# A fused selective-scan kernel: input products of a block together, one projection ahead of a wait, block 3's decays early, direction 1's preparation two units later

## The chip, the cores and the metric

The kernel runs on the 8 cores of one Trainium2 chip. Each core computes two of the sixteen sequences with the same program and no exchange between cores. The metric is the device time in microseconds of the slowest core. Three runs before the change gave 109.2, 108.44 and 108.38 us, median 108.44 us.

## The reference

Images are cut into 36 patches, projected to 192 channels, and joined with a class token and 77 text tokens, so a sequence has 114 tokens. After a layer norm comes a bidirectional selective scan (Mamba), then a small attention block with a gate. The part that this change touches is the scan:

```python
def step(h, inp):
    u_t, dt_t, B_t, C_t = inp
    dA = jnp.exp(dt_t[..., None] * A)
    h = h * dA + dt_t[..., None] * B_t[:, None, :] * u_t[..., None]
    y = jnp.einsum('bdn,bn->bd', h, C_t)
    return (h, y)
...
x_dbl = jnp.einsum('bdl,cd->bcl', xc, x_proj_w)
dt = jax.nn.softplus(jnp.einsum('brl,dr->bdl', dt_r, dt_w) + dt_b[None, :, None])
y = _selective_scan(xc, dt, A, Bm, Cm, D)
return y * jax.nn.silu(z)
...
out_r = _one_direction(xz[:, :, ::-1], conv1d_w_b, conv1d_bias_b, ...)
out = out_f + out_r[:, :, ::-1]
```

There are 384 inner channels (3 tiles of 128 partitions), 16 states, and two directions with weights of their own.

## The kernel before, in words

The scan is cut into 24 blocks (12 for direction 0, then 12 for direction 1) and each block into two units, one for each sequence: 48 units in all. A block is one group of 4 states of one channel tile; a unit has 4 states x 114 tokens = 456 columns on 128 partitions. Each unit passes through five engines:

- **ScalarE (ACT)** makes the decays of a block, `exp(dt * A)`, four instructions (`decay`, line L410, tile `dA`). Its program is one fixed list over the blocks; `ACT_AT` says after which block's decays each other job stands. These jobs prepare direction 1 (Silu with its two table loads, copies of rows, Abs, Exp, Copy, Ln), scale the skip terms (`dx`, L428), fold a weight (`woutc`, L506), copy the gate (`zT`, L517), and copy the transposed inputs (`turned`, L522) out of PSUM.
- **TensorE (PE)** makes the input products `dt*B*u` of a unit in PSUM. For a block there are two parts: `inputs_first(m)` writes one half of each unit, `inputs_second(m)` the other half, and the second may only start once the first has landed. In the rows these are `ps<-D,early`, four matmul instructions a part. PE also sums the weighed states into the output (`add_first(m)`, `add_second(m)`: `ps<-c,hc`, eight instructions each), does direction 1's projections (`x_proj`, `dt_proj`, `turn_b`), the gate projection (`ps<-win,cenA`), the transposes of direction 1's `dtu` (L1098), and fillers on a constant tile (`ps<-warm`). `PE_AT` says in which loop pass each stands.
- **VectorE (DVE)** runs the recurrence: one `TENSOR_TENSOR_SCAN` per unit (L683, tile `hs`). A scan waits for its block's decays, for its input products, and for the buffer of states six units back. Between scans DVE also prepares direction 1's step size: `s1` in two pieces (L703), `s2` (L708, `spr<-spw,spr`), and for each of the three channel tiles `dt` (L715) and `dtu` (L719). `DVE_AT` says after which scan each stands.
- **GpSimd (POOL)** multiplies the states of a block by C (`weigh`, L357, `hc<-hs,cbc`, two units in one instruction; the last four in single units) and makes the diagonal B tiles (`spread`, L343, `D<-eye,bT`). `POOL_AT` says after which blocks the spreads of direction 1 stand. The weigh of the block that holds the unit of `s2` or of a `dt` first waits for that piece of DVE work (for `dt`, until `dtu` is done too).
- **SyncE** moves C through DRAM to spread it over the partitions.

PE's loop pass `m` of before runs: `inputs_second(m)`, `add_second(m-3)`, fillers, the wait for scans up to unit 2m-1 (semaphore `hs`), `inputs_first(m+1)`, projections or transposes if their pass has come, `add_first(m-2)`, which waits for POOL's weigh of block m-2. So the second part of a block's products stands behind a wait for POOL.

Direction 1 can begin (block 12, unit 24) once `dt`, `dtu`, the transposes, the copies on ACT and the products have followed one another for each of its three channel tiles (blocks 12, 13, 14).

Of the kernel before, what the change touches and what calls it, by code (L numbers as in the profile page):

```python
# [13 lines left out]
ACT = mybir.ActivationFunctionType  # L14
# [21 lines left out]
EPS = 1e-5  # L36
TINY = 2.0 ** -126
NDA, NHB = 6, 3
ROW, PITCH = 240, 256
TURNED = UNITS - 2 * DK  # L40
ON_DVE = UNITS - 2
# [5 lines left out]

PE_AT = {'var': 8, 'gate': (9, 11), 'x_proj': 5, 'dt_proj': 6, 'dt_last': 7, 'dtu': (10, 11, 12), 'skip': (15, 20)}  # L50
ACT_AT = {'var': 9, 'gate': (11, 15), 'silu': 5, 'rows': 6, 'first': 7, 'exp': 8, 'log': 9, 'turned': (11, 13, 14), 'dx': (11, 15), 'woutc': 15}
DVE_AT = {'s1': (15, 16), 's2': 17, 'dt': (19, 21, 23)}
POOL_AT = (5, 6, 11, 15)
SPREAD0 = (0, 2, 4)
FILL = {1: 1, 2: 1}
LAST_FILL = 2
END_FILL = 1
PRO_FILL = (1, 2, 0, 2, 2)
LOOP_FILL = {8: 6, 11: 6}
CONV_PE = 2  # L60
XC_ORDER = (2, 0, 1)
CONV_POOL = 2
# [4 lines left out]
def fusion_block(nc, pat_in, wtok_in, c96_in, txt_in, win_in, c128_in, wdt_in, wout_in, wqk_in, wv_in, wp_in, wg2_in,  # L67
                 qc_in, mask_in, back_in, out, c_rows):
    ctx = ExitStack()
    with ctx:  # L70
# [154 lines left out]
        def turned_bank(i):  # L225

            return bank(PREP, 128, B * 128, 256 * (i % 2))
# [8 lines left out]
        def flat(x):  # L236
            return x.rearrange("p a n -> p (a n)")
# [152 lines left out]
        def _(ac):  # L390
# [73 lines left out]
            ac.wait_ge(s["turn"], 2)  # L464
            ac.activation(dtuT[:, 0, 1, :], bank(TURN, 128, B * 128), ACT.Copy).then_inc(s["dT1"], 1)
            decay(1, range(2, STATES))
            ac.wait_ge(s["turn"], 3)
            ac.activation(dtuT[:, 0, 2, :], bank(TURN, 128, B * 128, 256), ACT.Copy).then_inc(s["dT2"], 1)
            for m in range(2, BLOCKS):
                decay(m)  # L470
                if m == ACT_AT["silu"]:

                    ac.preload_act_table(ACT.Silu)
                    ac.wait_ge(s["cv1"], CONV_POOL)
                    for i in range(CONV_POOL):
                        ac.activation(xc[:, 1, i, :], bank(PREP, 128, NT, i * NT), ACT.Silu, bias=cb[:, 1, i:i + 1])\
                          .then_inc(s["xcs"], 1)
                    ac.wait_ge(s["tap"], 5)
                    ac.activation(xc[:, 1, CONV_POOL, :], tap[:, 0, :], ACT.Silu,
                                  bias=cb[:, 1, CONV_POOL:CONV_POOL + 1]).then_inc(s["xcs"], 1)  # L480
                    ac.preload_act_table_set(SETS)
                if m == ACT_AT["rows"]:
                    ac.wait_ge(s["xp"], 2)
                    ac.activation(rows[0:NX, 1, :, 0:HALF], lanes(bank(TURN, NX)), ACT.Copy).then_inc(s["rows1"], 1)
                if m == ACT_AT["first"]:
                    ac.wait_ge(s["bt"], 2 * B)
                    ac.activation(bT[:, 1, :], bank(TURN, 128, B * NS), ACT.Copy).then_inc(s["bT1"], 1)
                    ac.wait_ge(s["dtp"], DK + 2)
                    ac.wait_ge(s["s2"], DK)
                    ac.activation(flat(spe[:, 0:2, :]), bank(PREP, 128, 2 * NT), ACT.Abs).then_inc(s["xabs"], 1)  # L490
                if m == ACT_AT["exp"]:
                    ac.wait_ge(s["dtp"], DK + 3)
                    ac.activation(spe[:, 2, :], bank(TURN), ACT.Abs).then_inc(s["xabs"], 1)
                    ac.wait_ge(s["xabs"], DK + 2)
                    ac.activation(flat(spe[:]), flat(spe[:]), ACT.Exp, scale=-1.0).then_inc(s["xexp"], 1)
                if m == ACT_AT["log"]:
                    ac.wait_ge(s["xexp"], DK + 1)
                    ac.wait_ge(s["dtv"], DK)
                    ac.activation(flat(spw[:]), flat(spe[:]), ACT.Copy, bias=1.0).then_inc(s["w"], 1)
                    ac.activation(flat(spl[:]), flat(spe[:]), ACT.Ln, bias=one[:]).then_inc(s["xlog"], 1)  # L500
                if m in ACT_AT["dx"]:
                    skip_term(ACT_AT["dx"].index(m))
                if m == ACT_AT["woutc"]:
                    ac.wait_ge(s["wmean"], 3)
                    for k in range(DK):
                        ac.activation(woutc[:, k, :, 0:CP], wout[:, k, :].rearrange("p (m c) -> p m c", c=CP),  # L506
                                      ACT.Identity, bias=wmean[:, 1, k:k + 1]).then_inc(s["woutc"], 1)
                if m == ACT_AT["var"]:
                    ac.wait_ge(s["varT"], 1)
                    ac.activation(rstdT[:], bank(PREP, T, B), ACT.Ln, bias=eps[0:T]).then_inc(s["lnT"], 1)  # L510
                    ac.wait_ge(s["lnT"], 1)
                    ac.activation(rstdT[:], rstdT[:], ACT.Exp, scale=-0.5).then_inc(s["rstdT"], 1)
                if m in ACT_AT["gate"]:
                    b = ACT_AT["gate"].index(m)
                    ac.wait_ge(s["rstdT"], 1)
                    ac.wait_ge(s["zp"], b + 1)
                    ac.activation(zT[:, b, :], gate_bank(b), ACT.Copy, scale=rstdT[:, b:b + 1]).then_inc(s["zc"], 1)  # L517
                if m in ACT_AT["turned"]:

                    i = ACT_AT["turned"].index(m)  # L520
                    ac.wait_ge(s["turn"], DK + i + 1)
                    ac.activation(dtuT[:, 1, i, :], turned_bank(i), ACT.Copy).then_inc(s["dTd"], 1)  # L522
            ac.preload_act_table(ACT.Silu)
            ac.wait_ge(s["zc"], B)
            ac.activation(flat(zT[:]), flat(zT[:]), ACT.Silu).then_inc(s["zs"], 1)
# [63 lines left out]
        def _(ve):  # L589
# [83 lines left out]
            def scan(k):  # L673
                d, q, i, b = unit_of(k)
                m = block_at(k)
                ve.wait_ge(s["dA"], STATES * (m + 1))
                ve.wait_ge(s["bu"], k + 1)
                if k >= 2 * NHB:
                    ve.wait_ge(s["hc"], times(k - 2 * NHB))
                o, a, b_ = slot(hs, k), dA[:, d, m % PERDIR % NDA, b * UNIT:(b + 1) * UNIT], bu(k)  # L680
                if d:
                    o, a, b_ = o[:, ::-1], a[:, ::-1], b_[:, ::-1]
                ve.tensor_tensor_scan(o, a, b_, 0.0, op0=ALU.mult, op1=ALU.add).then_inc(s["hs"], 1)  # L683
# [159 lines left out]
        def _(pe):  # L843
# [94 lines left out]
            def inputs_second(m):  # L938

                pe.wait_ge(s["bu_half"], 2 * m + 2)  # L940
                half_input(2 * m, 1)
                half_input(2 * m + 1, 0).then_inc(s["bu"], 2)
# [105 lines left out]
            pe.wait_ge(s["s1"], DK)  # L1048
            pe.wait_ge(s["xabs"], DK)

            for m in range(BLOCKS):
                if m:
                    inputs_second(m)
                    if m >= 3:
                        add_second(m - 3)
                    if m == 1:
                        keep_warm(FILL[1], Y[1])
                        pe.wait_ge(s["dtuv"], DK)
                        turn_u(2, TURN, 256).then_inc(s["turn"], 1)
                        conv(1, 1, PREP, NT, 8, (2,))  # L1060
                    if m == 2:
                        conv(1, 1, PREP, NT, 8, (3,)).then_inc(s["cv1"], 1)
                        keep_warm(FILL[2], Y[1])
                    if m != PE_AT["var"]:
                        stay_warm(LOOP_FILL.get(m, 0))
                    pe.wait_ge(s["hs"], 2 * m)
                if m + 1 < BLOCKS:
                    inputs_first(m + 1)
                if m == PE_AT["dt_proj"]:
                    pe.wait_ge(s["rows1"], 1)  # L1070
                    turn_b(1)
                    for i in range(2):
                        dt_proj(1, i, bank(PREP, 128, NT, i * NT))
# [7 lines left out]
                for b in range(B):  # L1081
                    if m == PE_AT["gate"][b]:
# [3 lines left out]
                        else:  # L1086
                            pe.wait_ge(s["zc"], b)
                        gate_proj(b)
                if m in PE_AT["dtu"]:

                    i = PE_AT["dtu"].index(m)
                    if i == 0:
                        pe.wait_ge(s["lnT"], 1)
                    if i == 2:
                        pe.wait_ge(s["dTd"], 1)
                    pe.wait_ge(s["dtuv"], DK + i + 1)
                    for b in range(B):
                        last = pe.transpose(turned_bank(i)[:, 128 * b:128 * (b + 1)],  # L1098
                                            dtu[:, i, 2 * b:2 * b + 2, :].rearrange("p h c -> p (h c)"), ident)
                    last.then_inc(s["turn"], 1)  # L1100
                if 2 <= m < BLOCKS - 1:
                    add_first(m - 2)
                if m == PE_AT["x_proj"]:
                    pe.wait_ge(s["dT1"], 1)
                    x_proj(1, TURN)
            pe.wait_ge(s["ysum"], TURNED // 2)
            for k in range(TURNED, UNITS):
                if k < ON_DVE:
# [193 lines left out]
```

## Time and profile before

| | before |
|---|---|
| profiled execution, us | 108.4 |
| its span on the slowest core, us | 106.6 (cores 105.4 to 106.6) |
| median of three runs, us | 108.44 |
| PE busy | 91.7 us (86%) |
| DVE busy | 78.2 us (73%) |
| ACT busy | 73.7 us (69%) |
| POOL busy | 64.3 us (60%) |

A row of the timeline gives the start in us from the span's beginning, the time the group took, the engine, the line, the operation, what it writes and reads by the program's names with their sizes, how many instructions were merged into the row, and in brackets how long the engine stood idle before it and what released it. A group row of the page gives busy time, mean time in ns of one, and idle time. In the windows view each row is a stretch, and for each engine the busy us and the number of instructions in it. Instructions of one engine overlap a little in their records, so twelve scans of 1.08 us each start about 1.01 us apart.

### The profile page before, as it was taken

The numbers are of one execution on the slowest core, as the hardware profiler recorded it, in microseconds if no ns is written. First come the engines' busy times: TensorE is split into PE (matmuls) and PEld (weight loads), VectorE is DVE, ScalarE is ACT, GpSimd is POOL, SyncE is SP. The second block draws the span as 40 slices with busy tenths as digits, with TensorE's granted clock in tenths as the row PEclk, the third lists the DMA queues.
The fourth block names the chain that finished last, engine by engine and source line by source line (L and its number), as shares of the span: only waits on it lengthen the run. The fifth ranks groups of instructions, "written<-read, shape, count | busy, mean of one in ns | idle before, by whom it ended". The sixth has DMA issues, their size and how long they took to land.

```text
span 106.6 us, 2321 instructions; the slowest of 8 cores (105.4 to 106.6 us)
## 1 busy us (share of the span) xinstructions
PE 91.7 (86%) x856; PEld 63.8 (60%) x856; DVE 78.2 (73%) x137; ACT 73.7 (69%) x184; POOL 64.3 (60%) x62
## 2 busy tenths in 40 slices
PE   5998779989899799998999878877988789999790
PEld 2357665555448566775576656645756477868480
DVE  0001269599999995989999999998999952468721
ACT  4000477779599999999997999999980012775640
POOL 8500961430199999996666999999999900400000
PEclk9999999999999999999999999999999999999999
DMA  2989950019850000067700000000000000000002
GB/s 76 206 215 275 177 119 24 20 14 142 331 222 4 0 6 0 5 103 298 306 3 0 0 6 0 0 6 0 0 0 6 0 0 0 0 6 0 0 6 69
DMA packets 3420, 7.05 MB, mean 66 GB/s; under 512 B 1248, under 2 KB 2275, under 8 KB 3152
## 3 DMA queue, kind: packets, MB, share of 16 engines
q1 hardware_dynamic: 3296, 6.81, 23.5%
q8 instruction: 7, 0.11, 0.4%
q10 hardware_dynamic: 112, 0.09, 0.3%
q14 instruction: 5, 0.04, 0.1%
HBM read 6.68 MB, written 0.21 MB: 65 GB/s over the span
## 4 chain that ended last, share of the span: by engine, by line
PE 61%; DVE 18%; ACT 7%; POOL 7%; issue 5%; DVEq 0%; POOLq 0%; ACTq 0%
PE ps L845 58%; DVE hs L683 10%; POOL hc L357 6%; ACT dA L410 2%; ACT spl L419 1%; ACT spe L417 1%; DVE prob L824 1%; PE ps L1098 1%; DVE xin L614 1%; DVE spr L708 1%; ACT spe L415 1%; DVE nmax L795 1%; DVE zT L732 1%; POOL warm L295 1%; PE ps L1118 0%
## 5 line engine op out<-in xcount | busy, mean ns | idle before, releaser
L683 DVE TENSOR_TENSOR_SCAN hs<-dA,ps 128x456 f32<-128x456 f32 x48 | 49.3, 1084 | 2.2 <-ACT dA L410 1.4
L357 POOL TENSOR_TENSOR hc<-hs,cbc 128x912 f32<-128x912 f32 (+1 forms) x25 | 45.2, 1832 | 3.9 <-DVE dtu L719 2.8
L410 ACT ACTIVATE dA<-dt,negA 128x226 f32<-128x226 f32 x96 | 37.2, 471 | 1.1 <-DVE dt L715 0.5
L845 PE MATMUL ps<-D,early 57*128 57x228 f32 x192 | 30.3, 392 | 3.6 <-DVE hs L683 2.4
L845 PE MATMUL ps<-c,hc 64*114 64x64 f32 (+1 forms) x360 | 21.1, 226 | 3.7 <-POOL hc L357 3.2
L845 PEld LDWEIGHTS ps<-c,hc 64*114 64x114 f32 (+1 forms) x360 | 17.0, 132 | 11.4 <-POOL hc L357 7.7
L845 PEld LDWEIGHTS ps<-D,early 57*128 57x128 f32 x192 | 14.5, 186 | 8.0 <-DVE hs L683 4.9
L343 POOL TENSOR_TENSOR D<-eye,bT 128x456 f32<-128x456 f32 x8 | 7.7, 960 | 7.8 <-DVE dtu L670 6.2
L845 PE MATMUL ps<-warm 128*128 128x512 bf16 (+1 forms) x38 | 11.0, 421 | 1.3 <-POOL warm L295 1.3
L437 ACT ACTIVATE sq<-cenA 96x228 f32<-96x228 f32 x2 | 0.7, 385 | 9.5 <-DVE cenA L608 9.5
L845 PEld LDWEIGHTS ps<-warm 128*128 128x128 bf16 x38 | 3.7, 116 | 5.8 <-issue 4.2
L318 POOL TENSOR_TENSOR D<-c 128x512 f32<-128x512 f32 x3 | 3.1, 1037 | 6.5 <-DMA c<-in_c 6.5
L845 PE MATMUL ps<-xin,D 128*128 128x228 f32 (+3 forms) x24 | 5.8, 365 | 0.6 <-DVE xin L614 0.6
L593 DVE TENSOR_TENSOR hT<-c 96x4 f32<-96x4 f32 x1 | 0.2, 161 | 7.1 <-DMA c<-in_c 7.1
L385 POOL TENSOR_TENSOR xnO<-cenA,rstd 96x456 f32<-96x456 f32 x1 | 1.1, 1150 | 6.7 <-ACT rstd L395 6.7
L533 ACT ACTIVATE zs<-ps 128x342 f32<-128x342 f32 x1 | 0.5, 458 | 6.7 <-PE ps L1118 6.7
L845 PEld LDWEIGHTS ps<-xin,D 128*128 128x128 f32 x24 | 4.1, 189 | 1.5 <-issue 1.5
L845 PE MATMUL ps<-cenA,wqk 96*128 96x228 f32 (+2 forms) x16 | 3.7, 362 | 0.0
L845 PE MATMUL ps<-cenA,win 96*128 96x228 f32 x12 | 2.7, 362 | 0.6 <-DVE cenA L608 0.6
L845 PE MATMUL ps<-rows,wdt 13*128 13x228 f32 x12 | 3.1, 373 | 0.0
L845 PE MATMUL ps<-win,cenA 96*114 96x384 f32 x8 | 3.1, 509 | 0.0
L744 DVE TENSOR_TENSOR tap<-ps,rstd 32x228 f32<-32x228 f32 (+2 forms) x3 | 1.2, 385 | 2.6 <-ACT rstd L395 2.1
(169 smaller groups left out, 134.1 us busy)
## 6 DMA issues: line engine op xcount, KB each, us to landing
cbc<-c_rows SPq DMA_DIRECT2D x2, 1368.0 KB, 10.2
cbc<-c_rows SPq DMA_DIRECT2D x2, 456.0 KB, 6.1
early<-in_wtok SPq DMA_DIRECT2D x2, 288.0 KB, 4.4
win<-in_win SPq DMA_DIRECT2D x2, 288.0 KB, 6.9
wqk<-in_wqk SPq DMA_DIRECT2D x1, 312.0 KB
wout<-in_wout SPq DMA_DIRECT2D x1, 288.0 KB, 6.5
c<-in_c SPq DMA_DIRECT2D x1, 262.0 KB, 6.7
early<-in_pat SPq DMA_DIRECT2D x1, 216.0 KB, 3.0
```

Of the source, the lines that this page charges most:

```text
L295: gp.memset(warm[:], 0.0).then_inc(s["warm"], 1)
L318: gp.tensor_tensor(dst, ident.rearrange("p (o n) -> p o n", o=1).to_broadcast([128, n, 128]), src.rearrange("p (a o) -> p a o", o=1).to_br ...
L343: gp.tensor_tensor(diag_b(d)[:, q], eye[:].rearrange("p (x y c) -> p x y c", x=1, y=1) .to_broadcast([128, B, STATES, HALF]), b_cols[:, :, ...
L357: gp.tensor_tensor(o.rearrange("p (b n t) -> p b n t", b=n, t=T), x.rearrange("p (b n t) -> p b n t", b=n, t=T), c, ALU.mult).then_inc(s[" ...
L385: gp.tensor_tensor(xnO[0:CP, :, :], cenO[0:CP, :, :], rstd[0:CP, :].rearrange("p (o n) -> p o n", o=1).to_broadcast([CP, CK, NT]), ALU.mult)\
L410: ac.activation(dst[:, n, :, lo:hi], bt(dt[:, d, i, :])[:, :, lo:hi], ACT.Exp, scale=negA[:, d, i, q * STATES + n:q * STATES + n + 1]).the ...
L415: ac.activation(spe[:, i, :], bank(DT_BANK[i]), ACT.Abs).then_inc(s["xabs"], 1)
L417: ac.activation(spe[:, i, :], spe[:, i, :], ACT.Exp, scale=-1.0).then_inc(s["xexp"], 1)
L419: ac.activation(spl[:, i, :], spe[:, i, :], ACT.Ln, bias=one[:]).then_inc(s["xlog"], 1)
L683: ve.tensor_tensor_scan(o, a, b_, 0.0, op0=ALU.mult, op1=ALU.add).then_inc(s["hs"], 1)
L744: ve.tensor_tensor(scaled[p0:p1, j, :], ps[p0:p1, PROJ[j], 0:NT], r[p0:p1, :], ALU.mult)\
L845: return pe.matmul(o, w, x, start=start, stop=stop, **kw)
```

## The change

The constants move direction 1's `s1`, `s2` and `dt` each two units later on DVE, the matching jobs one block later on ACT and PE, and POOL's third spread of direction 1 from after block 11 to after block 8. On ACT, the decays of block 3 are made ahead of the copy of the last transposed input tile (and so ahead of block 2's); the `w` copy goes one block ahead of the logarithm; the third turned copy goes into the middle of block 14's decays. On PE, both parts of a block's input products are issued in the pass before (`inputs_first(m+1)`, `add_second(m-3)`, `inputs_second(m+1)`), `x_proj` goes ahead of the wait for the scans in pass 5, and in passes 11, 12 and 13 the order is `add_second`, transposes, `add_first`, six fillers, and only then the products of block m+1.

```diff
+DECAYS = (0, 1, 3, 2) + tuple(range(4, BLOCKS))
...
-PE_AT = {'var': 8, 'gate': (9, 11), 'x_proj': 5, 'dt_proj': 6, 'dt_last': 7, 'dtu': (10, 11, 12), 'skip': (15, 20)}
-ACT_AT = {'var': 9, 'gate': (11, 15), 'silu': 5, 'rows': 6, 'first': 7, 'exp': 8, 'log': 9, 'turned': (11, 13, 14), 'dx': (11, 15), 'woutc': 15}
-DVE_AT = {'s1': (15, 16), 's2': 17, 'dt': (19, 21, 23)}
-POOL_AT = (5, 6, 11, 15)
+PE_AT = {'var': 9, 'gate': (10, 14), 'x_proj': 5, 'dt_proj': 6, 'dt_last': 7, 'dtu': (11, 12, 13), 'skip': (17, 20)}
+ACT_AT = {'var': 10, 'gate': (11, 15), 'silu': 5, 'rows': 6, 'first': 7, 'exp': 8, 'w': 9, 'log': 10, 'turned': (11, 13, 14), 'dx': (15, 17),
+          'woutc': 15}
+DVE_AT = {'s1': (17, 18), 's2': 19, 'dt': (21, 23, 25)}
+POOL_AT = (5, 6, 8, 15)
...
-LOOP_FILL = {8: 6, 11: 6}
+LOOP_FILL = {9: 6, 11: 6, 12: 6, 13: 6}
...
             decay(1, range(2, STATES))
+            decay(DECAYS[2])
             ac.wait_ge(s["turn"], 3)
             ac.activation(dtuT[:, 0, 2, :], bank(TURN, 128, B * 128, 256), ACT.Copy).then_inc(s["dT2"], 1)
-            for m in range(2, BLOCKS):
-                decay(m)
+            def turned_copy(i):
+
+                ac.wait_ge(s["turn"], DK + i + 1)
+                ac.activation(dtuT[:, 1, i, :], turned_bank(i), ACT.Copy).then_inc(s["dTd"], 1)
+
+            for m in DECAYS[3:]:
+                if m == ACT_AT["turned"][2]:
+                    decay(m, range(0, 2))
+                    turned_copy(2)
+                    decay(m, range(2, STATES))
+                else:
+                    decay(m)
...
-                ve.wait_ge(s["dA"], STATES * (m + 1))
+                ve.wait_ge(s["dA"], STATES * (DECAYS.index(m) + 1))
...
             for m in range(BLOCKS):
                 if m:
-                    inputs_second(m)
-                    if m >= 3:
-                        add_second(m - 3)
...
-                    if m != PE_AT["var"]:
-                        stay_warm(LOOP_FILL.get(m, 0))
+                    if m == PE_AT["x_proj"]:
+                        pe.wait_ge(s["dT1"], 1)
+                        x_proj(1, TURN)
                     pe.wait_ge(s["hs"], 2 * m)
+                late = m in PE_AT["dtu"]
+                if late:
+                    add_second(m - 3)
+                    turn_back(PE_AT["dtu"].index(m))
+                    add_first(m - 2)
+                    stay_warm(LOOP_FILL[m])
                 if m + 1 < BLOCKS:
                     inputs_first(m + 1)
+                if m >= 3 and not late:
+                    add_second(m - 3)
+                if m + 1 < BLOCKS:
+                    inputs_second(m + 1)
...
-                if 2 <= m < BLOCKS - 1:
+                if 2 <= m < BLOCKS - 1 and not late:
                     add_first(m - 2)
-                if m == PE_AT["x_proj"]:
-                    pe.wait_ge(s["dT1"], 1)
-                    x_proj(1, TURN)
```

`turn_back(i)` holds the waits and transposes that stood in the loop before (wait for `dtuv`, two transposes, `turn`).

## Rows read from the trace of the kernel before

**Rows 1.** Windows, columns: PE, PEld, DVE, ACT, POOL busy; PEclk, DMA share, GB/s.

```profile
29.90:49.10 19.20, 17.71 (x209) 12.65 (x209) 17.18 (x19) 19.08 (x45) 19.17 (x12) 1.00 0.17 43
...
58.80:84.00 25.20, 20.43 (x298) 14.91 (x297) 24.64 (x25) 20.71 (x50) 25.20 (x17) 1.00 0.01 2
```

**Rows 2.** Timeline of VectorE, 40 to 60 us.

```profile
41.23 2.10 DVE L683 TENSOR_TENSOR_SCAN hs<-dA,ps 128x456 f32<-128x456 f32 x2 [1.37 <-ACT dA L410]
...
48.90 0.95 DVE L708 SCALAR_TENSOR_TENSOR spr<-spw,spr 128x684 f32<-128x684 f32 x1
...
51.77 0.53 DVE L715 TENSOR_TENSOR dt<-spl,spr 128x228 f32<-128x228 f32 x1
...
57.55 0.53 DVE L715 TENSOR_TENSOR dt<-spl,spr 128x228 f32<-128x228 f32 x1
...
58.43 2.09 DVE L683 TENSOR_TENSOR_SCAN hs<-dA,ps 128x456 f32<-128x456 f32 x2
```

**Rows 3.** Timeline of GpSimd, 44 to 64 us.

```profile
47.14 1.97 POOL L357 TENSOR_TENSOR hc<-hs,cbc 128x912 f32<-128x912 f32 x1
50.07 1.97 POOL L357 TENSOR_TENSOR hc<-hs,cbc 128x912 f32<-128x912 f32 x1 [0.96 <-DVE spr L708]
...
61.58 3.91 POOL L357 TENSOR_TENSOR hc<-hs,cbc 128x912 f32<-128x912 f32 x2
```

**Rows 4.** Timeline of all engines, 21.9 to 25 us, direction 0's preparation.

```profile
21.67 0.99 POOL L343 TENSOR_TENSOR D<-eye,bT 128x456 f32<-128x456 f32 x1 [1.63 <-DVE bT L642]
...
22.25 0.66 DVE L659 SCALAR_TENSOR_TENSOR spr<-spw,spr 128x228 f32<-128x228 f32 x1
...
24.72 0.39 DVE L659 SCALAR_TENSOR_TENSOR spr<-spw,spr 128x228 f32<-128x228 f32 x1
```

**Rows 5.** Timeline of ScalarE, 28 to 48 us.

```profile
29.43 0.38 ACT L468 ACTIVATE early<-ps 128x256 f32<-128x256 f32 x1 [1.35 <-PE ps L911]
29.71 6.08 ACT L410 ACTIVATE dA<-dt,negA 128x226 f32<-128x226 f32 x16
...
37.80 0.48 ACT L479 ACTIVATE xc<-tap,c 128x228 f32<-128x228 f32 x1
...
39.59 1.61 ACT L410 ACTIVATE dA<-dt,negA 128x226 f32<-128x226 f32 x4
...
42.92 0.54 ACT L490 ACTIVATE spe<-ps 128x456 f32<-128x456 f32 x1
```

**Rows 6.** Timeline of TensorE, 38.9 to 43.4 us.

```profile
39.06 1.35 PE L845 MATMUL ps<-xc,c 128*44 128x228 f32 x6
...
41.91 0.73 PE L845 MATMUL ps<-rows,wdt 13*128 13x228 f32 x3
```

**Rows 7.** Timeline of TensorE, 27.5 to 31 us.

```profile
29.96 1.38 PE L845 MATMUL ps<-D,early 57*128 57x228 f32 x8 [0.18 <-ACT early L468]
```

**Rows 8.** Timeline of TensorE, 52.5 to 60.5 us.

```profile
52.88 0.41 PE L1098 MATMUL ps<-c,dtu 128*128 128x128 f32 x2 [0.23 <-DVE dtu L719]
53.22 0.44 PE L845 MATMUL ps<-c,hc 64*114 64x64 f32 x8
...
54.26 0.51 PE L845 MATMUL ps<-warm 128*128 128x128 bf16 x6
...
55.38 1.55 PE L845 MATMUL ps<-win,cenA 96*114 96x384 f32 x4
```

**Rows 9.** Timeline of ScalarE, 57 to 66 us.

```profile
58.12 1.61 ACT L410 ACTIVATE dA<-dt,negA 128x226 f32<-128x226 f32 x4 [0.55 <-DVE dt L715]
...
61.39 1.23 ACT L428 ACTIVATE spe<-xc,c 128x228 f32<-128x228 f32 x3
```

**Rows 10.** Timeline of VectorE, 72 to 86.6 us.

```profile
73.24 10.11 DVE L683 TENSOR_TENSOR_SCAN hs<-dA,ps 128x456 f32<-128x456 f32 x10 [0.45 <-PE ps L845]
83.27 1.94 DVE L727 TENSOR_TENSOR hc<-hs,cbc 128x456 f32<-128x456 f32 x2
```

**Rows 11.** Timeline of GpSimd, 79 to 86 us.

```profile
77.95 6.12 POOL L357 TENSOR_TENSOR hc<-hs,cbc 128x912 f32<-128x912 f32 x5
```

More of the change, by code:

```diff
@@ L495, in _ @@
                     ac.activation(flat(spe[:]), flat(spe[:]), ACT.Exp, scale=-1.0).then_inc(s["xexp"], 1)
+                if m == ACT_AT["w"]:
+                    ac.wait_ge(s["xexp"], DK + 1)
+                    ac.activation(flat(spw[:]), flat(spe[:]), ACT.Copy, bias=1.0).then_inc(s["w"], 1)
                 if m == ACT_AT["log"]:
-                    ac.wait_ge(s["xexp"], DK + 1)
                     ac.wait_ge(s["dtv"], DK)
-                    ac.activation(flat(spw[:]), flat(spe[:]), ACT.Copy, bias=1.0).then_inc(s["w"], 1)
                     ac.activation(flat(spl[:]), flat(spe[:]), ACT.Ln, bias=one[:]).then_inc(s["xlog"], 1)
@@ L517, in _ @@
                     ac.activation(zT[:, b, :], gate_bank(b), ACT.Copy, scale=rstdT[:, b:b + 1]).then_inc(s["zc"], 1)
[L518 to L522, printed above, removed]
+                if m in ACT_AT["turned"][0:2]:
+                    turned_copy(ACT_AT["turned"].index(m))
             ac.preload_act_table(ACT.Silu)
@@ L1049, in _, with turn_back @@
             pe.wait_ge(s["xabs"], DK)
+            def turn_back(i):
+                if i == 0:
+                    pe.wait_ge(s["lnT"], 1)
+                if i == 2:
+                    pe.wait_ge(s["dTd"], 1)
+                pe.wait_ge(s["dtuv"], DK + i + 1)
+                for b in range(B):
+                    last = pe.transpose(turned_bank(i)[:, 128 * b:128 * (b + 1)],
+                                        dtu[:, i, 2 * b:2 * b + 2, :].rearrange("p h c -> p (h c)"), ident)
+                last.then_inc(s["turn"], 1)
             for m in range(BLOCKS):
                 if m:
-                    inputs_second(m)
-                    if m >= 3:
-                        add_second(m - 3)
                     if m == 1:
@@ L1088, in _ @@
                         gate_proj(b)
[L1089 to L1100, printed above, removed]
-                if 2 <= m < BLOCKS - 1:
+                if 2 <= m < BLOCKS - 1 and not late:
                     add_first(m - 2)
-                if m == PE_AT["x_proj"]:
-                    pe.wait_ge(s["dT1"], 1)
-                    x_proj(1, TURN)
             pe.wait_ge(s["ysum"], TURNED // 2)
```

## The prediction

> **What bounds the kernel now.** I read the windows first, then VectorE's timeline with its releasers, then GpSimd's beside it. In the loop (28 to 84 us) DVE scans almost without a break: 24.64 of 25.20 us in the second window [rows 1]. Ten scans take 10.11 us, 1.01 each [rows 10]. Its idle time is small: 1.37 us ahead of block 6, where ACT's decays are late behind two table loads [rows 2, 5], 0.45 us ahead of unit 38, where the products are late behind a wait for POOL [rows 10], and three pieces of 0.1 to 0.4. The reader should see next that POOL has no slack either: busy 19.17 of 19.20 us, then 25.20 of 25.20 [rows 1]. Between the two windows it stands idle only where it is told to wait for DVE: 0.96 ahead of 50.07 [rows 3]. So DVE may be made earlier only as far as it doesn't need POOL.
>
> **A link between the two that no semaphore shows.** `spr<-spw,spr` on 228 elements took 0.39 us at 24.72 with POOL idle, and 0.66 at 22.25, where POOL's spread ran until 22.66: it ended 0.25 after POOL [rows 4]. `s2` (684 elements) began at 48.90 and ended at 49.85, 0.74 after POOL's 49.11; `dt` began at 51.77 and ended at 52.30, 0.26 after POOL's 52.04 [rows 2, 3]. Three times the elements, three times the rest after POOL's end: as if the stream had not moved before it. I take that: a DVE instruction that reads two SBUF tiles stands still while a POOL instruction runs. Before, the waits written into POOL keep the cost at 0.1 to 0.3 us each. By the other reading, that both go on slowly, 0.41 us of overlap cost 0.27, so a third of the work gets done in it.
> The Trainium skill's page "SBUF — State Buffer" (Who interferes with whom) says that a VectorE instruction with two SBUF inputs and a GpSimd instruction that reads SBUF exclude one another, and that the later one is blocked for the other's whole length. By it the sum is the one below; by the slow-sharing reading of the same rows it would be 0.9 us lower, 108.4.
>
> **The change, part by part.**
> *Block 3's decays early.* They fill ACT's 1.35 us of idle time [rows 5]. Four decays cost 4 x 0.375 = 1.50; the copy of the third tile starts about 0.05 later, so block 2 has its products and decays just before scan 4 wants them: no cost. ACT is 1.46 us earlier from then on: Silu ends at 36.82 (38.28 - 1.46), block 6's decays at 39.74 (41.20 - 1.46).
> *Products together, x_proj ahead of the wait.* PE finishes block 5's products and an add at 37.39, x_proj takes 1.3 to 38.7 (1.35 with its tail) [rows 6], then two parts and an add between them, 1.4 [rows 7], so block 6 scans from 40.15 instead of 41.23. Block 8's decays stand behind Abs, which waits for dt_proj: PE gets to 42.36 with it instead of 42.64 [rows 6], Abs starts at 42.40 instead of 42.92 [rows 5], the decays end at 44.43, and scan 16 starts 0.25 late at 44.46. With four scans of 1.01, 0.1 for block 9's decays and the two pieces of `s1`, 0.85 (684 elements in all, an estimate from the 0.74 above with a start for each), DVE comes to `s2` at 49.46. No work is added to DVE; its gain up to here is about 1.3 us.
> *s2, two units later.* POOL isn't faster: same work, full since 29.9, weigh of block 7 until 49.11 [rows 1, 3]. Before, the weigh of block 8 then waited for `s2`; now only block 9's does, and block 8's starts at 49.07 and runs to 51.03. DVE arrives at 49.46, inside it, and `s2` ends at 51.03 + 0.73 = 51.76. Scan 20 starts at 51.68. Before it started at 52.65, behind a `dt` with `dtu` (0.88) that now comes later: of 1.3 us gained, 0.1 is left. This holds for any arrival between 49.1 and 51.
> *The third spread after block 8.* It follows `s2` (51.76 to 52.7), then the weigh of block 9 (to 54.62). DVE comes to its first `dt` at 53.70 and is held to 54.62: it ends at 54.87, a loss of 0.92 where before it was 0.28. The next two `dt` go in step with POOL as before, 2.89 apart (57.55 less 51.77, halved) [rows 2]: the third ends at 60.64. Before it ended at 58.08; two scans explain 2.02 of it, 0.55 is loss.
> *Late passes 11 to 13.* Per tile, from the end of `dtu`: 0.15, transposes 0.4, an add 0.4, fillers 0.5, both parts 1.38 [rows 7, 8], 0.11 to DVE, 2.8 us. Before, these had one block more of time and the products were never late. Now DVE has 2.9 for tile 0 (no stall); for tile 1 the copy stands behind block 13's decays, which wait for the second `dt`: 0.3 late; for tile 2 only two scans cover it: copy at 61.81 to 62.17, behind that fillers to 62.53 and parts to 63.9, scan 28 at 64.01 instead of 63.3, 0.7 late. Hidden if the cover holds: 0; at most each path in full with its filler: 1.8.
> *ACT behind it.* Block 14's decays end at 62.9, block 15's 1.5 later; skip terms 1.13 [rows 9] and `woutc`, also three instructions, about 1.05 follow as before; `zT` waits for the gate product, now in pass 14 (1.55 us of PE [rows 8]), to 66.64, and block 16's decays end at 68.70, where scan 32 wants them at 68.06: 0.65 late. The moved skip terms cost 0.1 ahead of scan 36. The moved fillers and variance lie in PE's idle time.
> *What is won back.* Products no longer wait for POOL in their own pass: the 0.45 at unit 38 [rows 10] goes, and with it a gap of 0.1 ahead of unit 30. At the end, before, the two weighs on DVE started at 83.27 but POOL ran to 84.07 (77.95 + 6.12) [rows 10, 11]; they ended 1.13 after it. Now POOL's last block of work starts at 61.32 instead of 61.58 [rows 3], carries no spread ahead of it, waits 1.1 for scans, and ends near 84.95; the last scan ends at 85.0. So DVE's end is 86.1 against 85.20.
>
> **Sum at DVE's end:** +0.55 (port, less what ACT and PE gained), +0.3 +0.7 +0.65 +0.1 (late chains), -0.55 (stalls won back), -0.8 (the wait at the end): +0.95, taken as +0.9. Behind it PE's adds, projections and attention are unchanged. The profiled execution took 108.4 (span 106.6), and the median is 108.44: **109.3 us**.
>
> **Rivals.**
> *1. The port costs nothing.* If SBUF reads didn't exclude one another, `s2` would end at 50.32, and the third `dt` at 58.2 instead of 60.64. With the same late chains the last scan starts 0.75 earlier than before and its weighs meet no POOL work (-0.8 again): 106.9. For it: DVE's stalls of 1.37 and more do go. Against: four rows with one rest. It would also come if DVE reached `s2` before 49.07, but 0.4 us are lacking, and then `dtu` would meet a spread that nothing holds back.
> *2. The late chains stay hidden,* as they were before: -1.75 at scan 47, but POOL, full from 61.3, ends near 83.8 and holds the last weighs, so only about -1.2: 108.1.
> *3. POOL's next instruction goes first.* The spread that waits at 51.03 takes the port ahead of `s2`, another 0.95; `dt` then loses less, net +0.3, and with late chains at their bound (1.8 instead of 1.0 for the products) the end is at +2.0: 110.4. The cast at the end of the loop started in the record at POOL's turn while DVE worked, which speaks against it. It decides if scan 20 starts after 52.3.
>
> **How the numbers follow.** My forecast (108.7 to 109.9) 0.40, rival 1 0.23, rival 2 0.19, rival 3 0.18. No change can be told from 1% of 108.44, 107.36 to 109.52. Faster: rival 1, 0.23. Slower: rival 3 and about two fifths of the forecast, 0.34. The same: 0.43. The range reaches from rival 1 to just short of rival 3, 106.9 to 110.2; the forecast's own is 108.7 to 109.9.
>
> **What would show it.** `s2` with about 2.3 us instead of 0.95 and the first `dt` with about 1.2 instead of 0.53; block 6's scans without the 1.37 stall; DVE idle ahead of scans 26, 28 (by PE) and 32 (by ACT), none at 38; POOL without a gap from 49 until about 54.6. Wrong if `s2` keeps under 1.1 us, or if scan 28 follows scan 27 at once.

## The result and the profile after

The changed kernel took 117.05 us (median of four runs, 116.3 to 117.84) against 108.82 for the kernel before beside it: a ratio of 1.075, interval [1.067, 1.082]. It is 7.5% slower, where I had forecast 109.3 us. The list of cores of its profiled run (116.3 us) tells where to look:

```profile
core 0: 107.2 us, clock 1.000
core 1: 107.0 us, clock 1.000
core 2: 112.2 us, clock 0.939
core 3: 114.4 us, clock 0.925
core 4: 112.2 us, clock 0.939
core 5: 107.2 us, clock 1.000
core 6: 114.3 us, clock 0.925
core 7: 107.4 us, clock 1.000
```

Four cores kept TensorE's full clock and took 107.0 to 107.4 us; four lost it for a while and took 112.2 to 114.4. Before, no core of the profiled run was under 0.998, and the spans were 105.4 to 106.6. In the four runs of the changed kernel 4, 6, 7 and 7 of the 8 cores lost clock. So there are two differences: about 1 us on every core, and 5 to 7 us more on a core whose clock falls. The time is that of the slowest core, so the second decides. Now and then a program on all cores runs some per cent longer, with a lower clock on the cores of one die, whatever the kernel; the ratios in this text leave such runs out.

**The 1 us.** Timeline of VectorE on core 0, at full clock throughout (columns as before):

```profile
48.95 3.04 DVE L719 SCALAR_TENSOR_TENSOR spr<-spw,spr 128x684 f32<-128x684 f32 x1
51.91 2.08 DVE L694 TENSOR_TENSOR_SCAN hs<-dA,ps 128x456 f32<-128x456 f32 x2
53.92 0.51 DVE L726 TENSOR_TENSOR dt<-spl,spr 128x228 f32<-128x228 f32 x1
...
59.68 0.51 DVE L726 TENSOR_TENSOR dt<-spl,spr 128x228 f32<-128x228 f32 x1
...
60.78 2.10 DVE L694 TENSOR_TENSOR_SCAN hs<-dA,ps 128x456 f32<-128x456 f32 x2 [0.16 <-ACT dA L412]
63.52 4.09 DVE L694 TENSOR_TENSOR_SCAN hs<-dA,ps 128x456 f32<-128x456 f32 x4 [0.65 <-ACT dA L412]
68.23 2.10 DVE L694 TENSOR_TENSOR_SCAN hs<-dA,ps 128x456 f32<-128x456 f32 x2 [0.62 <-ACT dA L412]
```

and of GpSimd on the same core:

```profile
46.43 3.92 POOL L359 TENSOR_TENSOR hc<-hs,cbc 128x912 f32<-128x912 f32 x2
50.28 0.98 POOL L345 TENSOR_TENSOR D<-eye,bT 128x456 f32<-128x456 f32 x1
52.22 1.96 POOL L359 TENSOR_TENSOR hc<-hs,cbc 128x912 f32<-128x912 f32 x1 [0.96 <-DVE spr L719]
```

`s2`, 0.95 us before [rows 2], takes 3.04. It is issued at 48.95 and ends at 51.99, 0.73 after the spread's end at 51.26: it stood still under the weigh of block 8 and then under the spread as well. The three `dt` cost what they did. Scans 26, 28 and 32 start 0.16, 0.65 and 0.62 late, and the gap of 0.45 ahead of scan 38 [rows 10] is gone. For scans 26 and 28 the brackets name ACT's decays, but these had long ended: those of block 14 at 62.44, while its products on TensorE ended at 63.42, 0.10 before scan 28. What came last there are the products; at scan 32 it is the decays, which ended at 68.20.

**The 5 to 7 us.** TensorE on core 3, timeline of the same stretch:

```profile
52.59 0.44 PE L856 MATMUL ps<-c,hc 64*114 64x64 f32 x8
54.76 0.49 PE L856 MATMUL ps<-c,hc 64*114 64x64 f32 x8 [1.73 <-DVE hs L694]
55.71 0.66 PE L1070 MATMUL ps<-c,dtu 128*128 128x128 f32 x2 [0.47 <-DVE dtu L730]
...
57.67 2.36 PE L856 MATMUL ps<-D,early 57*128 57x228 f32 x8
```

and the windows of that core (PE, PEld, DVE, ACT, POOL busy; PEclk, DMA share, GB/s):

```profile
50.00:55.00 5.00, 3.27 (x36) 1.94 (x34) 5.00 (x4) 2.63 (x8) 3.92 (x3) 1.00 0.24 99
55.00:72.00 17.00, 16.25 (x113) 10.62 (x109) 10.75 (x15) 9.40 (x25) 8.12 (x5) 0.50 0.00 1
72.00:84.00 12.00, 9.90 (x146) 7.96 (x146) 10.16 (x11) 10.64 (x29) 10.70 (x7) 1.00 0.01 1
```

While `s2` stood still, scans 20 and 21 were late, and TensorE, at the head of pass 11, had nothing to do for 1.73 us (a hole, from here on), then 0.47 more until `dtu`. Behind the hole the granted clock falls from 1.00 to 0.50 (the lower of its two levels, 1.2 GHz) and comes back after 17 us. On cores 3 and 6 the fall came 0.1 to 0.3 us behind the hole's end and lasted 17.1 us; on cores 2 and 4 it came 2.0 and 2.6 us behind it and lasted 13.7. This is the time in which direction 1's input products are made with nothing to spare: both parts of a block take 2.36 us at the low level, on core 0 1.41. VectorE waits for them, directly or through ACT:

```profile
60.13 2.10 DVE L694 TENSOR_TENSOR_SCAN hs<-dA,ps 128x456 f32<-128x456 f32 x2 [1.67 <-PE ps L856]
...
64.82 2.10 DVE L694 TENSOR_TENSOR_SCAN hs<-dA,ps 128x456 f32<-128x456 f32 x2 [1.88 <-PE ps L856]
69.52 4.15 DVE L694 TENSOR_TENSOR_SCAN hs<-dA,ps 128x456 f32<-128x456 f32 x4 [2.60 <-issue]
75.47 3.09 DVE L694 TENSOR_TENSOR_SCAN hs<-dA,ps 128x456 f32<-128x456 f32 x3 [1.80 <-ACT dA L412]
```

Together 7.95 us ahead of scans 24, 26, 28 and 32, against 1.43 on core 0: 6.5 of the 7.2 us between the two spans. (The other 0.7 came before: core 3 began its first scan at 26.46, core 0 at 25.77.) Ahead of scan 28, where the bracket names nobody, the products ended 0.11 us before it; ahead of scan 32 ACT's decays are late, because the copy of the gate before them had stood 2.77 us waiting for TensorE. The hole was the same on all eight cores (1.71 to 1.74 us); the clock fell behind it on four. The Trainium skill's page "TensorE: Matmul & The Clock Gate" (HAM oscillation — how this bites in real kernels) describes this fall as a matter of waits between bursts of matmuls. The rows agree that it comes behind a wait, but of eight cores with the same wait only four lost the clock.

### The profile page after: what moved, and what is told of

The parts are those of the page before. It is cut to its first block, busy times and chain, and to the rows that moved or that the text cites. A ratio compares the mean times of both kernels' runs of the same rounds, so it can differ in the third digit from the quotient of the medians.

```text
span 114.4 us, 2346 instructions; the slowest of 8 cores (107.0 to 114.4 us)
## 1 busy us (share of the span) xinstructions
PE 99.6 (87%) x868; PEld 70.6 (62%) x868; DVE 79.7 (70%) x137; ACT 74.3 (65%) x184; POOL 64.6 (56%) x62
## 3 DMA queue, kind: packets, MB, share of 16 engines
q1 hardware_dynamic: 3296, 6.81, 21.9%
## 4 chain that ended last, share of the span: by engine, by line
PE 59%; DVE 15%; ACT 11%; POOL 8%; issue 5%; DVEq 0%; POOLq 0%; ACTq 0%
PE ps L856 56%; POOL hc L359 7%; DVE hs L694 6%; ACT dA L412 5%; DVE spr L719 3%; PE ps L1070 2%; ACT spl L421 1%; ACT spe L419 1%; DVE prob L835 1%; DVE xin L625 1%; ACT spe L417 1%; DVE nmax L806 1%; DVE zT L743 0%; ACT spe L503 0%; POOL warm L297 0%
## 5 line engine op out<-in xcount | busy, mean ns | idle before, releaser
L856 PE MATMUL ps<-D,early 57*128 57x228 f32 x192 | 34.5, 442 | 4.5 <-DVE hs L694 2.9
L856 PEld LDWEIGHTS ps<-c,hc 64*114 64x114 f32 (+1 forms) x360 | 19.1, 142 | 8.6 <-issue 2.8
L856 PE MATMUL ps<-c,hc 64*114 64x64 f32 (+1 forms) x360 | 21.9, 236 | 2.6 <-DVE hs L694 2.1
L856 PEld LDWEIGHTS ps<-D,early 57*128 57x128 f32 x192 | 16.4, 207 | 11.6 <-DVE hs L694 5.3
L856 PE MATMUL ps<-warm 128*128 128x512 bf16 (+1 forms) x50 | 13.0, 405 | 1.3 <-POOL warm L297 1.3
L856 PEld LDWEIGHTS ps<-warm 128*128 128x128 bf16 x50 | 5.1, 125 | 6.1 <-issue 4.2
L475 ACT ACTIVATE early<-ps 128x256 f32<-128x256 f32 x3 | 1.2, 384 | 6.8 <-PE ps L1070 6.8
L531 ACT ACTIVATE zT<-ps,rstdT 114x384 f32<-114x384 f32 x2 | 1.2, 582 | 3.4 <-PE ps L856 3.4
```

The source lines that it names most:

```text
L856: return pe.matmul(o, w, x, start=start, stop=stop, **kw)
```

## The experiments

The theories: **clock**, the hole that `s2` opens on TensorE costs the 5 to 7 us through the clock; **port**, `s2` is long because VectorE and GpSimd exclude one another; and against the first **order**, the late order of passes 11 to 13 is at fault by itself.

### Filling the hole

```diff
+                    if m == 11:
+                        stay_warm(18)
                     pe.wait_ge(s["hs"], 2 * m)
```

> The changed kernel with 18 more fillers on TensorE in pass 11, ahead of its wait for the scans, where it stood idle for 1.72 us before add_second(8). Theory (clock): the 7 us on the slow cores come from TensorE's clock falling to 0.5 after this hole. With the hole filled every core keeps a clock near 1.00 and a span near those of the cores that kept it in the changed kernel (107.0 to 107.4), so 109.2 to 109.6, about 1% over the kernel before. Rival (order): the late order of passes 11 to 13 leaves TensorE too little work whether the hole is filled or not; then some cores still show 0.92 to 0.94 and the time stays at 115 to 118.

Measured: 109.79 us, ratio 1.010 [1.006, 1.014], clock 1.000 on every core of the profiled run, spans 106.8 to 108.0. TensorE on core 0:

```profile
52.76 1.18 PE L856 MATMUL ps<-warm 128*128 128x128 bf16 x18
54.55 0.44 PE L856 MATMUL ps<-c,hc 64*114 64x64 f32 x8 [0.62 <-DVE hs L694]
...
70.90 0.66 PE L856 MATMUL ps<-D,early 57*128 57x228 f32 x4 [1.09 <-DVE hs L694]
```

Of the changed kernel's 7.5%, 6.5 were the clock: 18 fillers in a hole of 1.72 us give them back, and nothing of the order was touched. Order falls as the cause of the 5 to 7 us. The fillers don't keep the clock always: in two of the nine runs (113.5 and 114.93 us) the four cores of one die showed 0.845 to 0.970, and in two of the sixteen runs of the kernel before beside it (112.0 and 112.79 us) four cores and one lost clock too. Nor does the length of a hole alone decide: one of 1.09 us stands at 69.81 to 70.90 on core 0, in a later stretch of the loop, one of 1.08 to 1.10 on each of the other cores, and in the profiled run no clock fell behind any of them. `s2` still took 3.06 us. This is the kernel to compare the others with.

### The third spread back after block 11

```diff
-POOL_AT = (5, 6, 8, 15)
+POOL_AT = (5, 6, 11, 15)
```

> The changed kernel with the third spread of direction 1 back after block 11 (as before the change); nothing else. Theory (port): s2 is held by weigh of block 8 and by the spread behind it (3.04 us). Without the spread there it ends about 0.95 earlier (about 2.1 us), TensorE's hole in pass 11 shrinks from 1.72 to about 0.8 us, undisturbed cores gain about 0.9 by the third dt, lose it again to the spread that now lies ahead of block 12's work on GpSimd, end at 106.3 to 107.3; fewer cores or none lose clock: 108.5 to 110. Rival (s2 is slow by itself, or only weigh 8 holds it): s2 keeps 3 us, the clock falls as in the changed kernel, 116 to 118.

Measured: median of four 116.11; the profiled one took 109.69 with all cores at 0.999 or above, each of the other three had one to four cores between 0.91 and 0.97. VectorE in the profiled run, core 0:

```profile
49.36 2.11 DVE L719 SCALAR_TENSOR_TENSOR spr<-spw,spr 128x684 f32<-128x684 f32 x1
...
56.26 0.86 DVE L726 TENSOR_TENSOR dt<-spl,spr 128x228 f32<-128x228 f32 x1
...
60.03 1.03 DVE L730 TENSOR_TENSOR dtu<-dt,xc 128x228 f32<-128x228 f32 x1
```

`s2` is 0.95 us shorter, one spread, as the port says; the weigh of block 8 alone held it now. New collisions took part of it back: the second `dt` (0.86 instead of 0.53) ran into the weigh of block 10, and the third `dtu` (1.03 instead of 0.40) into the spread in its new place. The time of that one run is the time of the kernel with 18 fillers (109.69 against 109.79 us). The clock I had wrong: with the hole at 0.78 us and no fillers, three of four runs lost it on some core. Only the first run has a trace, and there it held, so where it fell in the others isn't shown.

### Preparation where it was, the rest of the change kept

```diff
-PE_AT = {'var': 9, 'gate': (10, 14), ..., 'dtu': (11, 12, 13), 'skip': (17, 20)}
-DVE_AT = {'s1': (17, 18), 's2': 19, 'dt': (21, 23, 25)}
-POOL_AT = (5, 6, 8, 15)
-LOOP_FILL = {9: 6, 11: 6, 12: 6, 13: 6}
+PE_AT = {'var': 8, 'gate': (9, 11), ..., 'dtu': (10, 11, 12), 'skip': (15, 20)}
+DVE_AT = {'s1': (15, 16), 's2': 17, 'dt': (19, 21, 23)}
+POOL_AT = (5, 6, 11, 15)
+LOOP_FILL = {8: 6, 11: 6}
...
-                late = m in PE_AT["dtu"]
+                late = False
```

with the transposes back ahead of `add_first`, after the products, the fillers ahead of the wait for the scans, and ACT's `var`, `w`, `log` and `dx` where they were.

> The changed kernel with direction 1's preparation (DVE, ACT, TensorE, spreads, fillers) where it was before the change; kept are the products of a block together, x_proj ahead of the wait, block 3's decays early, and the third turned copy inside block 14's decays. Theory: the loss is all in the preparation's new place. DVE gains 1.3 us ahead of s2, but GpSimd's weigh of block 7 holds s2 to the same end as before, so that gain is void; what stays are the 0.45 ahead of unit 38 and part of the wait at the end: 107.4 to 108.2 with clock 1.00 on all cores. Rival (the products' new order costs or the clock falls with it): 109 or more.

Measured: 110.13 us (median of four). The undisturbed cores of the profiled run took 105.7 to 106.6, those of before 105.4 to 106.6: no loss, but hardly a gain. `s2` was issued 0.23 us earlier after the first scan than before and took 1.18 on core 0 instead of 0.95, so it ended at the same time: 23.39 us after the first scan in both (medians over cores). That a gain ahead of `s2` is lost again was expected, but of the 1.3 us that I had counted on there only 0.23 arrived: VectorE stood idle for 1.58 us ahead of `s1`, waiting for Abs on ACT (0.37 before). Three cores lost clock, which was not expected: TensorE had got a hole of 0.97 to 0.98 us in pass 9 on all eight, shown here on core 1. There the clock fell 1.3 us behind its end, on cores 4 and 6 0.9 and 1.0 us behind it.

```profile
47.84 0.66 PE L856 MATMUL ps<-D,early 57*128 57x228 f32 x4 [0.98 <-DVE hs L694]
```

### The same with ten fillers in that hole

```diff
-LOOP_FILL = {8: 6, 11: 6}
+LOOP_FILL = {8: 6, 9: 10, 11: 6}
```

> e3_prep_early with 10 fillers more on TensorE, in pass 9 ahead of its wait for the scans, where e3 had a hole of 0.98 us and three cores fell to half clock behind it. Theory (clock): every core keeps 1.00, and the cores show what e3's undisturbed cores show, 105.7 to 106.6: 107.7 to 108.3, at or 0.5% under the kernel before. Rival (the products' new order makes the clock fall, hole or not): cores at 0.95 to 0.97 as in e3, 110 again.

Measured: 108.43 us, ratio 0.9963 [0.9928, 0.9999]; in 10 of 12 runs every core kept its clock. That is 0.1 us above the range that I had given. In the profiled run core 2 lost it (0.982), but at 11.8 us, ahead of the first scan; in the loop all eight kept it, with a hole of 0.92 to 0.97 us at about 68. So the products' new order does not itself lower the clock. The gain is at most 0.7%.

### Block 3's decays late again

```diff
-DECAYS = (0, 1, 3, 2) + tuple(range(4, BLOCKS))
+DECAYS = (0, 1, 2, 3) + tuple(range(4, BLOCKS))
```

with `decay(DECAYS[2])` taken out, on the kernel with 18 fillers.

> The kernel with 18 fillers (e1_fill18) with block 3's decays back behind block 2's. Theory (GpSimd bounds it at s2): ACT is 1.4 us later, DVE comes to s2 about 1 us later, still inside weigh of block 8 or the spread, and leaves it at the same time: same time as e1_fill18 within 0.3 us. Rival (DVE bounds it): about 1 us slower than e1_fill18.

Measured: 109.69 us against 109.79, ratio to before 1.007 [1.004, 1.010]. VectorE on core 0:

```profile
49.92 1.97 DVE L718 SCALAR_TENSOR_TENSOR spr<-spw,spr 128x684 f32<-128x684 f32 x1
```

VectorE comes to `s2` 1.04 us later than with the early decays (24.22 instead of 23.18 us after its first scan) and leaves it at the same moment (26.20, 26.24), 0.72 after GpSimd's spread. Here GpSimd sets the time, and the early decays are worth nothing.

### GpSimd's waits one block earlier

```diff
-                if DVE_AT["s2"] in range(k, k + n):
+                if DVE_AT["s2"] - 2 in range(k, k + n):
...
-                    if DVE_AT["dt"][i] in range(k, k + n):
+                    if DVE_AT["dt"][i] - 2 in range(k, k + n):
```

with the third spread after block 11 and the 18 fillers.

> e1_fill18 with GpSimd's waits for s2 and for the three dt moved one block earlier (weigh of block 8 waits for s2, of block 9 for the first dt) and the third spread back after block 11, so that GpSimd stands idle when VectorE comes to each of them. Theory (port): s2 takes 0.85 to 1.0 us instead of 3.06, each dt at most 0.53, and the third dt ends about 2.2 us earlier than in e1 (32.3 us after the first scan instead of 34.5). What it brings in the end is less, since GpSimd then has one more weigh and one spread behind it: 108.5 to 109.2. Rival (s2 takes 3 us for another reason, such as its 684 elements from tiles written by ACT): s2 stays near 3 us and the time at 109.8.

Measured: 113.79 us, ratio 1.045. VectorE and, below it, TensorE on core 0:

```profile
48.66 0.85 DVE L719 SCALAR_TENSOR_TENSOR spr<-spw,spr 128x684 f32<-128x684 f32 x1
...
56.97 2.10 DVE L694 TENSOR_TENSOR_SCAN hs<-dA,ps 128x456 f32<-128x456 f32 x2 [1.69 <-PE ps L856]
...
64.93 2.10 DVE L694 TENSOR_TENSOR_SCAN hs<-dA,ps 128x456 f32<-128x456 f32 x2 [2.98 <-PE ps L856]
```

```profile
54.65 0.44 PE L856 MATMUL ps<-c,hc 64*114 64x64 f32 x8 [0.59 <-POOL hc L359]
...
62.04 0.44 PE L856 MATMUL ps<-c,hc 64*114 64x64 f32 x8 [1.70 <-POOL hc L359]
```

This settles the port: with GpSimd idle the same instruction takes 0.85 us instead of 3.06. And wherever GpSimd held it, it ended 0.72 or 0.73 after GpSimd did, whether it lasted 1.18, 1.97, 2.11 or 3.04 us in all: hardly any of its work was done before, which rules out that both go on slowly. The time I expected was wrong by nearly 5 us. Each weigh now starts later, and in the late passes `add_first`, which waits for a weigh, stands ahead of the products: scans 24 and 28 waited 1.69 and 2.98 us. The clock fell on all cores (0.953 to 0.985), on seven of them 1.0 to 2.1 us behind the hole of 1.70 us that the last row shows, on core 7 just before its end. A wait moved off VectorE came back through GpSimd and TensorE.

### The kernel before without its fillers

```diff
-LOOP_FILL = {8: 6, 11: 6}
+LOOP_FILL = {8: 0, 11: 0}
```

> The kernel before without its twelve fillers in passes 8 and 11; nothing else changes. Theory (clock): fillers carry no data, so without them the scans can't get later by themselves; if TensorE's idle time there is what lowers the clock, some cores now show 0.93 to 0.97 and the time is 110 to 116. Rival (the fall needs the change's late order or its long hole of 1.7 us): all cores at 1.00 and 108.2 to 108.6.

Measured: 110.4 us, ratio 1.014 [1.008, 1.021]. The list of cores of the profiled run:

```profile
core 0: 108.3 us, clock 0.952
core 1: 105.4 us, clock 1.000
core 2: 105.4 us, clock 1.000
core 3: 108.2 us, clock 0.968
core 4: 107.3 us, clock 0.968
core 5: 108.4 us, clock 0.952
core 6: 107.3 us, clock 0.967
core 7: 105.4 us, clock 1.000
```

and TensorE on core 0:

```profile
46.07 1.20 PE L845 MATMUL ps<-avg,sq 96*114 96x1 f32 x8 [0.34 <-DVE spr L703]
```

Twelve matmuls that carry no data are worth 1.4%, and only through the clock: cores that keep it take 105.4 us, no more than before. The kernel before stood at the edge. Where its six fillers of pass 8 had been, all eight cores had a gap of 0.32 to 0.36 us. On core 0 the clock fell 0.6 us behind it, on the other four 0.8 to 3.0 us behind; a gap so short doesn't by itself say where the clock falls.

### Fillers off the late path

```diff
-LOOP_FILL = {9: 6, 11: 6, 12: 6, 13: 6}
+LOOP_FILL = {9: 6, 11: 6, 12: 0, 13: 0}
```

on the kernel with 18 fillers.

> e1_fill18 without the six fillers of pass 12 and of pass 13, which stand between the transposes and the products of blocks 13 and 14. Theory (late chains): they lie on the path to scan 28 and cost nearly all of their 0.5 us there: the gap ahead of scan 28 falls from 0.65 to about 0.2, scan 32 stays held by ACT's decays (0.6 and more, since these don't move), so the end gains at most 0.2: 109.5 to 109.8, clock 1.00. Rival (TensorE needs them): cores fall below 0.98 and the time is over 112.

Measured: 109.64 us, ratio 1.009 [1.005, 1.012]. VectorE, core 0:

```profile
63.73 4.09 DVE L694 TENSOR_TENSOR_SCAN hs<-dA,ps 128x456 f32<-128x456 f32 x4 [0.38 <-ACT dA L412]
68.57 2.10 DVE L694 TENSOR_TENSOR_SCAN hs<-dA,ps 128x456 f32<-128x456 f32 x2 [0.75 <-ACT dA L412]
```

The products of block 14 begin on TensorE, in the kernel with 18 fillers, at

```profile
62.52 1.79 PE L856 MATMUL ps<-D,early 57*128 57x228 f32 x12
```

and here, with ACT's copy of the third turned tile below them, at

```profile
62.23 1.84 PE L856 MATMUL ps<-D,early 57*128 57x228 f32 x12
61.79 0.38 ACT L475 ACTIVATE early<-ps 128x256 f32<-128x256 f32 x1 [0.23 <-PE ps L1070]
```

Scan 28 gains 0.27 us, not 0.5: the products, which it waits for in both kernels, start only 0.29 earlier, since they need ACT's copy, and that ends at 62.17 as before. (The bracket's decays of block 14 had ended at 62.92.) Scan 32 loses half of it again to ACT's decays. The late chain has two links side by side, and shortening one shows the other. One core lost its clock in the profiled run (0.984), at 10.9 us, far ahead of the place of the fillers.

### The end of the loop

Two kernels on the one with the preparation early and ten fillers. The first:

```diff
-          'woutc': 15}
+          'woutc': 18}
```

The second keeps the products together alone:

```diff
-DECAYS = (0, 1, 3, 2) + tuple(range(4, BLOCKS))
+DECAYS = (0, 1, 2, 3) + tuple(range(4, BLOCKS))
...
-                    if m == PE_AT["x_proj"]:
-                        pe.wait_ge(s["dT1"], 1)
-                        x_proj(1, TURN)
                     pe.wait_ge(s["hs"], 2 * m)
...
+                if m == PE_AT["x_proj"]:
+                    pe.wait_ge(s["dT1"], 1)
+                    x_proj(1, TURN)
```

> e5_prep_early_fill with ScalarE's three woutc instructions (about 1.05 us) after block 18's decays instead of after block 15's. In e5 scan 32 starts 0.56 us late, held by block 16's decays behind them. Theory (GpSimd bounds the end of the loop): the gap ahead of scan 32 goes and the last scan starts about 0.5 earlier, but GpSimd's last weigh doesn't end earlier by more than 0.1, and VectorE's last two weighs wait for it: same time as e5, 108.2 to 108.6. Rival (the scans on VectorE bound it): 0.5 us faster than e5, 107.8 to 108.0.

> The kernel before with only the products of a block together (and the fillers of e5 in pass 9, the third turned copy inside block 14's decays): block 3's decays and x_proj where they were. Theory (GpSimd holds s2 to the same end, so 1 us gained ahead of it is void): s2 ends where it ended, the 0.45 us ahead of scan 38 is gone, 108.2 to 108.6, the same as e5 within 0.2. Rival (the early decays and x_proj carry e5's gain): 108.6 to 109.2, 0.4 slower than e5.

Measured: 108.34 us, ratio 0.9956 [0.9930, 0.9982], and 108.8 us, 0.9993 [0.9964, 1.0022]. With `woutc` later, VectorE and GpSimd on core 0 end the loop so:

```profile
76.95 5.05 DVE L694 TENSOR_TENSOR_SCAN hs<-dA,ps 128x456 f32<-128x456 f32 x5
81.93 2.98 DVE L738 TENSOR_TENSOR hc<-hs,cbc 128x456 f32<-128x456 f32 x2
```

```profile
79.46 4.20 POOL L359 TENSOR_TENSOR hc<-hs,cbc 128x456 f32<-128x456 f32 x4
```

The last scan starts 0.65 us earlier after the first than in the kernel with `woutc` at 15 (54.85 instead of 55.50), and VectorE's last two weighs take 2.98 us instead of 2.23, because GpSimd works until 83.66: everything won on VectorE is waited away there. GpSimd bounds the end of the loop, as expected. The products alone came out 0.3% above the kernel with early decays and `x_proj`, with intervals that overlap, and VectorE ended the loop 0.5 us later after its first scan (59.22 against 58.73), so the rival is the likelier: ACT waited for dt_proj ahead of Abs, VectorE stood idle for 1.28 us ahead of `s1` (0.37 before), and `s2` came 0.57 us later than before. In one of its twelve runs (113.06 us) the four cores of one die showed 0.919 to 0.970.

## Why the prediction was wrong

Step by step, on cores at full clock (core 0 of both profiles):

- **That VectorE stands still under GpSimd** was right, and three runs show it (`s2` 3.06, 2.11 and 0.85 us with two, one and no GpSimd instructions in its way). The size was off: I let `s2` end at 51.76 on core 3, it ended at 52.69. GpSimd's waiting spread went ahead of it, the mechanism of rival 3, which I had put at 0.18. The first `dt` then met no one (0.51 us where I had 1.2), and the two errors nearly cancelled, by luck: the third `dt` was to end 2.56 us later than before and ended 2.80 later, counted from the first scan (31.62 to 34.42). The term of +0.55 for the port was 0.78.
- **VectorE's arrival at `s2`** (predicted 23.0 us after the first scan, measured 23.18) was right, and so was **that the gain ahead of it is lost under GpSimd**.
- **The late chains:** predicted 0.3, 0.7, 0.65 and 0.1 ahead of scans 26, 28, 32 and 36; measured 0.16, 0.65, 0.62 and 0.04, behind the engines that I had named, TensorE at 26 and 28 and ACT at 32. The path from `dtu` to the end of the products, 2.69 of my 2.8 us, took 2.70 for tile 0 (54.87 to 57.57); the six terms that I wrote down for the 2.8 add up to 2.94, since the rows overlap a little.
- **The end:** the last scan was to start 1.75 later than before and, counted from the first scan, did (55.80 to 57.55). VectorE's last weigh was to end 0.95 later and ended 1.18 later (58.84 to 60.02), since the wait for GpSimd at the end shrank by 0.57, not by 0.8. The span of core 0 grew from 106.2 to 107.2. The kernel with the hole filled measured 1.010 times before, the forecast was 1.008.
- **The failed step** is one that I did not cost. I wrote that the moved fillers and variance lie in PE's idle time, and that scan 20 would be held to 51.68, and did not ask what TensorE does meanwhile. The same numbers gave it: at the head of pass 11 it waits for scan 21. Its work before that starts when scan 19 ends, 49.46, and takes 1.38 for the products, 1.55 for the gate and 0.44 for an add, so it ends near 52.8 by this estimate; scan 21 ends at 53.8, and `dtu` at 55.3. That is a hole of about 1 us (1.73 measured on core 3, where TensorE was done at 53.03 and scan 21 ended at 54.7), where before the loop's longest on TensorE was 0.74 to 0.76. I had read the granted clock as 1.00 in both windows [rows 1] and took it as given. What the runs showed in its place: the hole, and behind it a clock of 0.50 for 13.7 to 17.1 us on four cores, 6.5 of the 7.5 per cent. None of my rivals had the clock in it, so the measured time lay outside every case.

How much a fall costs could not be read from the rows of before, all at full clock; that it could happen could have been one of the cases, on the slow side.

## What to carry to other kernels

An engine's idle time is not free when the engine is TensorE: when a change makes another engine late, look for the holes that this opens on TensorE, and what stands behind them with no slack; a long one is a warning and not a verdict, so try the kernel with fillers in it. Before moving a VectorE instruction with two SBUF inputs, write down which GpSimd instruction will be running when it is issued, and which one is queued behind that. And where an engine is full for 20 us, a gain on another engine ahead of their next meeting is lost again.

## What the runs showed of the hardware

- TensorE's clock fell to 0.50 behind holes of 1.72 us (on 4 of 8 cores of the changed kernel), 1.70 (8 of 8, with GpSimd's waits earlier), 0.98 (3 of 8), and, with twelve fillers fewer, 0.6 to 3.0 us behind a gap of 0.34 (5 of 8). It did not fall in the profiled runs behind 1.09 us at about 70 us (8 of 8 cores kept it, with 18 fillers) nor behind 0.92 to 0.97 at about 68 (8 of 8, with the preparation early and ten fillers); without the ten fillers it did once, 2.2 us behind 1.07 us at about 70, on the core that had lost it before. What sets these apart was not tried. With the same program and the same hole some cores keep the clock and others don't, and from run to run it is other cores. On core 3 of the changed kernel it stayed down for the whole of a 17 us stretch.
- A waiting VectorE instruction did not get its turn between two GpSimd instructions issued back to back: `s2` let the weigh and the spread pass on all eight cores (3.04 to 3.07 us). At the end of the loop, between GpSimd's last weigh and the cast behind it, it differed by core in the same run: on six of the changed kernel's cores VectorE's weigh went first (it ended 0.49 us after GpSimd's on core 0, and the cast took 0.69), on cores 6 and 7 the cast did (0.28 and 0.27, VectorE's weigh ending 0.71 us after GpSimd's). What decides was not tried.
- What stays open: the two fastest kernels (0.9963 and 0.9956) end the loop no earlier after their first scan than the kernel before (58.73 and 58.74 against 58.76 us). Where their 0.4% come from the profiles don't show.
